# Jobs at other places in the queues of four engines, the first norm's statistics in the embedding stage, one pair of tiles for the transposed maxima

### What does this kernel compute?

```python
h = tanh(concat([emb1[x // 128], emb2[x % 128]]) @ W.T + b)        # (32, 512, 64)
h = h + attn(_layernorm(h), Wq, Wk, Wv, Wo, bo)                    # H = 8, D = 32
h = h + einsum("bsi,oi->bso", _layernorm(h), weight) + bias
# attn: wei = q @ k.T * D**-0.5 + slope[head] * (s - t), causal, softmax; out @ Wo + bo
# _layernorm(x) = (x - mean) / sqrt(var + 1e-5)
```

### Which lines change?

Some jobs stand at other places in the lists of PE, ACT, DVE and POOL. The jobs for the first norm's statistics, moments, logarithm and shift leave the rows: `bn_stats` of a sequence now follows the one-hot of a later one in the embedding turns, sequence 0 is finished in FILL[0] and all 31 others together in FILL[1], step 14, with elementwise operations over 124 columns in place of `bn_aggr`. The transposed maxima of both head groups share one pair of tiles, `nm_high` and `nm_low`, so that the copy of one group waits until the other's has been loaded from it.

```diff
+
+NORM_PARTS = [(0, 1), (1, BATCH)]
 CODE_PARTS = [(1, 3), (3, 5), (5, 7), (7, TURNS)]
-PE_JOBS = [(-20, "x", 0), (-17, "qk", 0), (-17, "qk", 1), (-15, "qk", 2), (-10, "qk", 3), (11, "max", 0),
-           (13, "v", 0), (16, "v", 1), (21, "max", 1), (29, "mix", 0), (29, "mix", 1), (32, "mix", 2),
-           (33, "mix", 3), (38, "mix", 4), (39, "mix", 5), (42, "mix", 6), (44, "mix", 7), (47, "y", 0),
-           (54, "ft", 0), (57, "fo", 0)]
-ACT_JOBS = [(-26, "rsqrt1", 0), (-21.5, "apply1", 0), (-21.5, "apply1", 1), (-19.5, "x", 0), (-17, "qk", 0),
-            (-16, "qk", 1), (-13.5, "qk", 2), (-9, "qk", 3), (12.5, "max", 0), (14, "v", 0), (17, "v", 1),
-            (22, "max", 1), (35.5, "log", 0), (35.5, "norm", 0), (44, "log", 1), (44, "norm", 1),
-            (50, "rsqrt2", 0), (53, "apply2", 0), (53, "apply2", 1), (55, "ft", 0), (58.5, "fo", 0)]
-DVE_JOBS = [(-28, "bn1", 0), (-27, "moments1", 0), (-25, "shift1", 0), (-18.5, "x", 0), (-16.5, "qk", 0),
-            (-14.5, "qk", 1), (-12.5, "qk", 2), (-8.5, "qk", 3), (13, "max", 0), (22.5, "max", 1),
-            (22.5, "tails", 0), (26.5, "tails", 1), (31.5, "tails", 2), (37.5, "norm", 0), (38, "tails", 3),
-            (45.5, "norm", 1), (47.5, "y", 0), (47.5, "bn2", 0), (49.5, "moments2", 0), (51, "shift2", 0)]
-POOL_JOBS = [(21, "diagonals", 0), (22, "diagonals", 1), (23, "diagonals", 2), (37, "diagonals", 3),
-             (40, "h_bo", 0)]
+PE_JOBS = [(-20, "x", 0), (-17, "qk", 0), (-17, "qk", 1), (-16, "qk", 2), (-10, "qk", 3), (10, "max", 0),
+           (15, "v", 0), (17, "v", 1), (21, "max", 1), (29, "mix", 0), (32, "mix", 1), (32, "mix", 2),
+           (32, "mix", 3), (39, "mix", 4), (39, "mix", 5), (42, "mix", 6), (43, "mix", 7), (47, "y", 0),
+           (53, "ft", 0), (56, "fo", 0)]
+ACT_JOBS = [(-22, "apply1", 1), (-21.5, "apply1", 0), (-19.5, "x", 0), (-17.5, "qk", 0), (-17.5, "qk", 1),
+            (-14, "qk", 2), (-9, "qk", 3), (12, "max", 0), (16, "v", 0), (17.5, "v", 1), (20.5, "max", 1),
+            (35.5, "log", 0), (36, "norm", 0), (43.5, "log", 1), (45, "norm", 1), (50, "rsqrt2", 0),
+            (52, "apply2", 1), (52, "apply2", 0), (54, "ft", 0), (58.5, "fo", 0)]
+DVE_JOBS = [(-18.5, "x", 0), (-16, "qk", 0), (-16, "qk", 1), (-12.5, "qk", 2), (-7.5, "qk", 3),
+            (12.5, "max", 0), (22, "max", 1), (22.5, "tails", 0), (26.5, "tails", 1), (31.5, "tails", 2),
+            (37.5, "norm", 0), (38, "tails", 3), (45.5, "norm", 1), (47.5, "y", 0), (48, "bn2", 0),
+            (48.5, "moments2", 0), (50.5, "shift2", 0)]
+POOL_JOBS = [(28, "diagonals", 0), (29, "diagonals", 1), (42, "diagonals", 2), (42, "diagonals", 3),
+             (48, "h_bo", 0)]
...
-        nm_high = [sb(f"nm_high{g}", [HG * T, P], F32R) for g in range(GROUPS)]
-        nm_low = [sb(f"nm_low{g}", [HG * T, P], F32R) for g in range(GROUPS)]
-        bn1 = sb("bn1", [P, T, 6])
+        nm_high = sb("nm_high", [HG * T, P], F32R)
+        nm_low = sb("nm_low", [HG * T, P], F32R)
-        mv1 = sb("mv1", [P, T, 2])
-        logv = sb("logv", [P, 2, T])
-        rstd1 = sb("rstd1", [P, T])
+        logv = sb("logv", [P, T])
+        rstd1 = sb("rstd1", [P, BATCH * T])
-        shift1 = sb("shift1", [P, T])
+        shift1 = sb("shift1", [P, BATCH * T])
...
+        bn1 = probs[:, 1, 1, 2:4, :].rearrange("p k n -> p (k n)")[:, 0:BATCH * T * 6].rearrange("p (t s) -> p t s", s=6)
+        mean_sum, mean_gap, var1, logv1 = (probs[:, 1, 1, 4, i * BATCH * T:(i + 1) * BATCH * T] for i in range(4))
...
                     n = row.b + d
                     sp.wait_ge(nm_row, 2 * n + g + 1)
-                    for part, rows in enumerate((nm_high[g], nm_low[g])):
+                    for part, rows in enumerate((nm_high, nm_low)):
                         sp.dma_start(stack[row.par(d)][ALIBI_ROWS + part:ALIBI_ROWS + part + 1, 0, g * HG:(g + 1) * HG,
                                                        :].bitcast(F32), rows[:].bitcast(F32)).then_inc(nm_loaded[g], 16)
...
                 if row.has(d):
                     n = row.b + d
-                    await_count(act, nm_loaded[g], 16 * 2 * n)
+                    await_count(act, nm_loaded[1 - g], 16 * 2 * (n + g))
                     act.wait_ge(nmt_ready, 2 * n + g + 1)
-                    act.mul(nm_high[g][:], bank_of("max", g)[0:HG * T, 0:P], -1.0).then_inc(nm_high_done, 1)
+                    act.mul(nm_high[:], bank_of("max", g)[0:HG * T, 0:P], -1.0).then_inc(nm_high_done, 1)
             def log_sums(row, d, g):
...
+            def rsqrt_first(part):
+
+                first, last = NORM_PARTS[part]
+                at = slice(first * T, last * T)
+                act.wait_ge(var1_done, part + 1)
+                act.activation(logv1[:, at], var1[:, at], ACT.Ln, bias=eps[:, 0:1]).then_inc(log1_done, 1)
+                act.wait_ge(log1_done, part + 1)
+                act.activation(rstd1[:, at], logv1[:, at], ACT.Exp, scale=-0.5).then_inc(rstd1_done, 1)
...
+                    act.wait_ge(shift1_done, norm_part(n) + 1)
+                                             bias=shift1[:, n * T + t:n * T + t + 1],
+                                             scale=rstd1[:, n * T + t:n * T + t + 1])
...
                     embed_turns(row, r, tanh_row)
                     if row is FILL[1] and r == max(EMBED_AT):
                         act.preload_act_table_set("natural_log_exp_and_others")
+                    if row in FILL and r == RSQRT1_AT:
+                        rsqrt_first(FILL.index(row))
                     for d, name, c in jobs_at(ACT_JOBS, r):
                         work[name](row, d, c)
                     exp_bank(row, r)
...
+            def one_hot_and_statistics(turn, i, r):
+
+                one_hot(turn, i, r)
+                b = TURN * turn + i
+                for n in range(1 if b == TURN else b - 2, b - 1):
+                    first_statistics(n)
+
...
+            def first_statistics(n):
+
+                for t in range(T):
+                    if t == 0:
+                        dve.wait_ge(h_done, n + 1)
+                    ins = dve.bn_stats(bn1[:, n * T + t, :], h_all[:, n, t, :])
+                ins.then_inc(bn1_done, 1)
+
+            def first_variance(part):
+
+                first, last = NORM_PARTS[part]
+                at = slice(first * T, last * T)
+                mean = (bn1[:, at, 1], bn1[:, at, 4])
+                dve.wait_ge(bn1_done, last)
+                dve.tensor_tensor(mean_gap[:, at], *mean, ALU.subtract).then_inc(part1_done, 1)
+                dve.tensor_tensor(var1[:, at], bn1[:, at, 2], bn1[:, at, 5], ALU.add).then_inc(part1_done, 1)
+                dve.tensor_tensor(mean_sum[:, at], *mean, ALU.add).then_inc(part1_done, 1)
+                dve.wait_ge(part1_done, 4 * part + 3)
+                dve.scalar_tensor_tensor(out=mean_gap[:, at], in0=mean_gap[:, at], scalar=0.25, in1=mean_gap[:, at],
+                                         op0=ALU.mult, op1=ALU.mult).then_inc(part1_done, 1)
+                dve.wait_ge(part1_done, 4 * part + 4)
+                dve.scalar_tensor_tensor(out=var1[:, at], in0=var1[:, at], scalar=1.0 / C, in1=mean_gap[:, at],
+                                         op0=ALU.mult, op1=ALU.add).then_inc(var1_done, 1)
+
+            def first_shift(part):
+
+                first, last = NORM_PARTS[part]
+                at = slice(first * T, last * T)
+                dve.wait_ge(rstd1_done, part + 1)
+                dve.scalar_tensor_tensor(out=shift1[:, at], in0=mean_sum[:, at], scalar=-0.5, in1=rstd1[:, at],
+                                         op0=ALU.mult, op1=ALU.mult).then_inc(shift1_done, 1)
             def last_tails(row, d, pair):
+            work = {"tails": last_tails, "shift2": shift_second, "x": x_low, "qk": qk_low, "max": max_low, "norm": normalise,
             def iteration(row):
                 for r in range(STEPS):
+                    embed_turns(row, r, one_hot_and_statistics)
+                    if row in FILL and r == VARIANCE1_AT:
+                        for n in range(0, 1) if row is FILL[0] else range(BATCH - 2, BATCH):
+                            first_statistics(n)
+                        first_variance(FILL.index(row))
+                    if row in FILL and r == SHIFT1_AT:
+                        first_shift(FILL.index(row))
                     for d, name, c in jobs_at(DVE_JOBS, r):
                         work[name](row, d, c)
...
+VARIANCE1_AT, RSQRT1_AT, SHIFT1_AT = 14, 14, 15
+
```

More of the change, by code:

```diff
@@ L221, in build @@
         bn1_done = sem("bn1_done")
-        mv1_done = sem("mv1_done")
+        part1_done = sem("part1_done")
+        var1_done = sem("var1_done")
         log1_done = sem("log1_done")
@@ L260, in weight_bank, with norm_part @@
             return (-1, r + STEPS - LAG) if r < LAG else (0, r - LAG)
+        def norm_part(n):
+            return [first <= n < last for first, last in NORM_PARTS].index(True)
         def jobs_at(jobs, at):
@@ L539, in invert_sums @@
```

(37 more changed lines are left out.)

### What did one profiled run look like?

The page is one execution under the profiler, slowest core; times in us unless marked ns, Lnnn a source line. Parts: engine busy times, 40 slices in busy tenths (PEclk is TensorE's granted clock), DMA queues, the critical chain, the costliest instruction groups (busy, mean ns, idle before and its releaser), DMA issues.

```text
span 945.0 us, 22944 instructions
## 1 busy us (share of the span) xinstructions
PE 870.4 (92%) x7495; PEld 614.6 (65%) x7495; DVE 721.5 (76%) x3008; ACT 695.0 (74%) x1540; POOL 694.4 (73%) x839
## 2 busy tenths in 40 slices
PE   3758999999999999999999999999999999999984
PEld 2656666666666666666666666666667666666653
DVE  4437888888888888888888788888888888887652
ACT  3333777777887887777788788777778878877563
POOL 7100988888888888888888888878888888888750
PEclk9875999999999999999999999999999999999897
DMA  5755555555556655556455655555655565555300
GB/s 164 259 108 129 123 119 119 133 130 135 119 119 140 138 127 119 119 133 141 111 131 120 138 133 129 120 117 137 141 117 119 123 142 133 119 125 120 72 8 12
DMA packets 86719, 116.72 MB, mean 124 GB/s; under 512 B 32773, under 2 KB 36421, under 8 KB 85829
## 3 DMA queue, kind: packets, MB, share of 16 engines
q1 hardware_dynamic: 86600, 115.26, 52.0%
HBM read 9.09 MB, written 4.26 MB: 14 GB/s over the span
## 4 chain that ended last, share of the span: by engine, by line
PE 80%; ACT 7%; DVE 4%; DMA 4%; SPq 3%; issue 2%; ACTq 0%; DVEq 0%
PE m_bank L850 18%; PE o_bank L885 18%; PE s_bank L868 17%; PE b_bank L950 6%; PE l_bank L898 6%; PE b_bank L969 3%; PE a_bank L930 3%; ACT inv_sum L539 2%; ACT log_sum L531 2%; SPq L364 2%; ACT probs L491 2%; DVE unused L680 2%; PE a_bank L919 2%; PE a_bank L920 2%; PE a_bank L908 2%
## 5 line engine op out<-in xcount | busy, mean ns | idle before, releaser
L680 DVE CUSTOM_DVE_ANT_0 unused<-m_bank,causal 128x512 bf16<-128x512 f32 (+3 forms) x1024 | 460.5, 485 | 135.9 <-PE m_bank L850 126.3
L491 ACT ACTIVATE probs<-s_bank 128x512 f32<-128x512 f32 x640 | 369.4, 596 | 79.3 <-PE s_bank L868 78.8
L419 POOL TENSOR_SCALAR_AFFINE_SELECT probs<-probs 128x640 f32<-128x640 f32 (+2 forms) x384 | 173.7, 485 | 196.6 <-ACT probs L491 196.3
L850 PE MATMUL m_bank<-stack 98*128 98x512 f32 (+3 forms) x1024 | 300.1, 356 | 10.7 <-DMA stack<-stack 8.6
L868 PE MATMUL s_bank<-stack 100*128 100x512 f32 (+3 forms) x1024 | 273.7, 329 | 25.4 <-ACT probs L491 22.1
L850 PEld LDWEIGHTS m_bank<-stack 98*128 98x128 f32 x1024 | 177.9, 194 | 141.5 <-issue 116.4
L303 POOL TENSOR_TENSOR tail<-probs 128x768 f32<-128x768 f32 x124 | 227.6, 1836 | 10.3
L868 PEld LDWEIGHTS s_bank<-stack 100*128 100x128 f32 x1024 | 184.8, 191 | 56.0 <-issue 26.5
L885 PE MATMUL o_bank<-probs,values 128*32 128x512 f32 (+3 forms) x2048 | 192.1, 448 | 2.0 <-DVE mixed L719 2.0
L306 POOL TENSOR_TENSOR tail<-tail,probs 128x512 f32<-128x512 f32 x124 | 158.9, 1282 | 9.7
L309 POOL TENSOR_TENSOR tail<-tail,probs 128x256 f32<-128x256 f32 x124 | 91.1, 735 | 9.7
(11 more groups left out here) (103 smaller groups left out, 1074.0 us busy)
## 6 DMA issues: line engine op xcount, KB each, us to landing
stack<-nat SPq DMA_DIRECT2D x768, 128.0 KB, 2.4
stack<-codes_scratch SPq DMA_DIRECT2D x3, 2048.0 KB, 9.1
out_dram<-out_sb SPq DMA_DIRECT2D x32, 128.0 KB, 2.3
probs<-codes_scratch SPq DMA_DIRECT2D x4, 256.0 KB, 6.2
probs<-codes_scratch SPq DMA_DIRECT2D x1, 1024.0 KB, 10.7
stack<-nm_high SPq DMA_DIRECT2D x64, 8.0 KB, 1.8
stack<-nm_low SPq DMA_DIRECT2D x64, 8.0 KB, 1.8
probs<-in_L_attn_Wq_dram SPq DMA_DIRECT2D x2, 64.0 KB, 4.9
```

Source lines behind the costliest of these rows:

```text
L419: ins = pool.affine_select(out=part, in_=part, compare_op=ALU.is_ge, fill=0.0, base=0, pattern=[[0, width], [1, P]], channel_multiplier=-1)
L491: act.activation(probs[:, g, half, k, :], s_bank[idx % 2][:], ACT.Exp).then_inc(exp_done, 1)
L680: ins = dve.tensor_tensor_reduce(out=unused[:, r % 2, col:col + extent * P], in0=src[:, col:col + extent * P], in1=causal[:, SEQ - extent ...
L850: ins = pe.matmul(dst[:, col:col + extent * P], st[0:ALIBI_ROWS, 0, head, diag:diag + P], st[0:ALIBI_ROWS, 1, head, 0:extent * P], start=T ...
```

### How long did it take before?

| | before |
|---|---|
| time, median of 3 runs | 945.94 us (945.81 to 948.59) |
| the profiled execution: its time / its span | 946.73 / 945.0 us |
| busy over the span: PE, DVE, ACT, POOL | 870.4, 721.5, 695.0, 694.4 us |
| 300 to 500 us: PE, DVE, ACT, POOL busy | 194.54, 164.67, 158.70, 163.42 us |
| PE waits for ACT ahead of `s_bank`, whole span | 22.1 us, 33 times, the longest 1.6 |
| PE waits for the copy `stack<-stack` | 8.6 us, once |
| chain: last SP issue of the first loads of `stack` ends / the copy `stack<-stack` runs | 61.67 / 61.79 to 68.67 us |
| PE busy / granted clock, 60 to 80 us | 10.04 us / 0.61 |
| DVE on the first norm: statistics L754, 128 of them / moments L763, 128 | 19.1 / 12.0 us |
| ACT's waits for the second norm's moments (L544 <- DVE L744) | 39.7 us |

### What was expected?

The prediction took PE to set the pace in the steady rows, busy 194.54 of 200 us. From 945.9 us it took 11 for waits and added 4 for the fill: 939 us, range 926 to 952.

### What happened to the run time?

The kernel now needs 3.9% less time.

| | before | after |
|---|---|---|
| median of 4 runs | 945.88 us (943.06 to 948.59) | 908.65 us (905.22 to 911.49) |
| ratio, with its 95% interval | | 0.9605 (0.956 to 0.9651) |
| the profiled execution: its time / its span | 946.73 / 945.0 us | 905.22 / 903.4 us |
| one row, mean of 24 rows | 26.28 us | 24.93 us |
| first `m_bank` of row 0 starts at | 68.91 us | 71.87 us |

The kernel is 37 us faster (41.5 us in the profiled executions; the one of after was the quickest of its four). Some 3 us of these 41.5 belong to the end of the execution of before and not to the change: there the granted clock was 0.70 and 0.62 of full speed from 885 to 890 and from 890 to 895 us, and the row around it (from one output projection to the next) took 26.81 us, where after took 22.54 us.

The account below looks back on a forecast made before the run.

Parts of the forecast that it names:

- What the order can win: Steady rows: half of PE's 22.1 us of waits for ACT's exponentials goes, 0.35 us a row or 11 us.
- Which jobs delay the exponential: ACT in the rows: four first-norm applications and the output copy, 1.65 and 0.38 us between exponentials, exceed a 1.31 us step.
- The first norm's work: Rows: a logarithm and an exponential of 128x4 leave ACT; DVE loses about 1.1 us a row, only helping others keep up.
- The fill: Before the rows: fourth projection's low part moves from 47.04 to 56-58 us, ALiBi copy from 61.8 to 66; cost 4 us.
- The strongest way to the other side: Step 10 transpose: PE waits 0.3 us a row for DVE, 10 us; exponentials win only 6; 954 us; chance of slower 0.25.

### Why was the prediction wrong?

It foresaw a faster kernel, and its size was far off: 939 us, 926 to 952, against 908.65 us.

**What the order can win.** The prediction took the waits for exponentials in the table of waits, 22.1 us over the span, for all that a better order of jobs could win in the rows, and counted on half of them, 11 us. This is the step that failed: time that PE books as busy was put at nothing, and the waits at half. The main cause of the outcome is that the row fell from 26.28 to 24.93 us, 43 us over 32 rows, in two nearly equal parts. 0.64 us a row are waits between banks of scores; in the table of waits PE's waits for exponentials fell from 22.1 to 1.8 us. The other 0.69 us a row come from five stretches instead of seven. A stretch is a run of matmuls with weights of 32 columns (the products with the values and the sums) among full-width ones. By the starts of single matmuls each stretch costs PE 0.33 us: 0.09 on the way in, 0.02 in its first four matmuls, 0.11 on the way out, 0.11 in the first full-width matmul behind. The profile books this as busy time, so it looked like work that cannot shrink; PE's busy time fell by 23.0 us with the same 7495 matmuls.

The Trainium skill, "TensorEngine Tiling (Array Packing)", section "Key Properties", says that changing the tiling mode drains TensorE. The trace agrees in that the next matmul starts 0.42 us behind the last four of 384 columns when it is a full-width one, and 0.30 us when it is one more of 32 columns. The Trainium skill, "Perfetto Trace Analysis", section "Identifying the Most-Contended Engine", says that matmul busy time is not a good measure of how close a kernel is to roofline. The trace agrees in that PE was 97% busy before (194.54 of 200 us), and the row still lost 5%.

**The parts do not add up.** The joined stretches alone, on the kernel before, cost 5.5 us (951.65 against 946.11): PE came 0.68 us a row sooner and waited 0.82 us more for exponentials, because ACT had the first norm's logarithm, the copy of the values, the copy for the linear layer, a logarithm and an inverse in steps 14 and 15. The whole change without the joined stretches gained only 7.1 us (938.69 against 945.77). Both together gained 37.2. Of the 0.97 us a row between the whole change and the one without joined stretches, 0.69 are the two stretches and 0.28 a wait of the fifth mix job for the first group's inverse, which the old place of that job brings with it. Moving the values and the first inverse to later steps took 13.5 us off the kernel with joined stretches and the second group's logarithm and inverse spread (948.08 to 934.59, beside runs of before that lay 2.2 us higher).

**Which jobs delay the exponential.** The prediction put PE's one visible wait down to the four applications of the first norm and the copy of the output between two exponentials. Wrong: with only these split, the row stayed at 26.27 us. The wait stood behind the second group's logarithm and inverse, where ACT first waits 0.53 us for the last sums. With these two and the last mix job spread over three places, the wait fell from 9.7 to 2.9 us in 400 us of trace, yet the time by 5.3 us only, since most of it came back at the next step.

**The first norm's work.** "A logarithm and an exponential of 128x4" off ACT in each row was counted without a size of its own. All new places, with the first norm's jobs left in the rows, gave 917.11 us, the whole change 908.65: 8.5 us less. The rows differ at one step, where 0.41 us of wait behind that logarithm became 0.09. That kernel also kept two pairs of tiles for the maxima; what sharing one pair costs was not measured alone.

**The fill.** The way was right, the sizes roughly: the low part of the fourth projection behind eight more one-hots was to come at 56 to 58 us and came at 55.41; the start of row 0 was to be 4 us late and was 2.96 us late (71.87 against 68.91). That difference has a spread of its own: in seven kernels with the low part at its old place row 0 started between 66.72 and 69.28 us, in three with the new place between 71.87 and 72.59. Most of SP's issues of these loads take 0.60 us, but in each trace one to three take 1.2 to 2.3 us. With the first norm's jobs left in the rows the start was 72.08 us, so no cost of the statistics shows.

**The strongest way to the other side**, a wait of PE for DVE at the earlier transpose of the maxima, did not come: the transpose starts without a wait. But another wait for DVE's maxima did: the weight loader waits for `row_max` ahead of a bank of scores 35 times, 12.2 us, between 100 and 860 us, where it was twice and 0.5 us before. By the distances it costs 0.20 us a row at step 7, which the table of PE's waits does not show, and which is within the 1.11 us between banks that are left.

**Open.** Between the kernel with joined stretches, spread logarithm and later values (934.59 us) and that with all new places (917.11 us) lie 17.5 us, 0.67 us a row. They belong to the remaining places (projections, maxima, the norms' applications, the linear layer, POOL's jobs) together; these were not tried one by one. By the distances, 0.49 of the 0.67 us lie in steps 3 to 7, where ACT's jobs for the first two projections and the second group's maxima now stand at earlier places; that they are the cause is not shown.

### What carries over to other kernels?

Where PE is the pacing engine, look at the distances between the starts of its matmuls, not at its busy share: each stretch of 32-column matmuls among full-width ones cost this kernel about a third of a microsecond, there and back (0.69 us a row for two fewer), though the profile shows no wait for it. But a longer burst on PE only pays if the engines that empty its banks have room in the same steps; here joining alone made the kernel 5.5 us slower. Test an edit of the order together with the one that makes that room, because each alone may read as useless or harmful. A wait in the table is worth its length only if no other wait stands right behind it: here 0.45 us a row at one place were worth 0.10.

### What did the runs show of the hardware?

All figures are distances between the starts of successive matmuls from 110 to 850 us, in the traces of before and after. The granted clock was 1.00 from 100 to 870 us in both.

- Four matmuls on four parts of 32 columns start 0.006 to 0.007 us apart. The next four start 0.30 us later at 384 columns, 0.20 at 256 and 0.09 at 128. If a full-width matmul comes next instead, it starts 0.42, 0.31 and 0.20 us later: 0.11 us more, whatever the length.
- On the way in, the last full-width matmul of 128 columns takes 0.15 us to the next start instead of 0.06, and the first four of 384 columns 0.33 instead of 0.30.
- The first full-width matmul of 512 columns behind a stretch takes 0.34 us to the next start, where it takes 0.24 us behind a projection of the values (for 256 columns 0.22, and 0.12 behind a projection of 512 columns). This is not the mark of the stretch alone: behind a transpose (`row_max` or `ffn_in`) the same 512 columns take 0.31 to 0.33 us.
- A transpose with 16 columns of weights (`row_max`) shows nothing on its own way out: the next `m_bank` starts 0.03 us behind it.
